# 13x13 convolution by row differences: nesting the differences twice on 64-row strips

### What does this kernel compute?

```python
# x: (16, 64, 192, 192) f32;  per image, v = group_norm(x), groups of 2 channels
F_att, F_idt = v[:, :16], v[:, 16:]
k = gelu(mean(F_att) @ w1.T + b1) @ w2.T + b2            # a 3x3 filter per image and channel
out_dk = depthwise_conv3x3(F_att, k)
out_lk = conv(F_att, lk_filter)                          # 16 -> 16 channels, 13x13, padding 6
out = einsum(concat(out_lk + out_dk, F_idt), fusion_w) + fusion_b   # 1x1, 64 -> 64 channels
return x + out
```

### What does the change do?

Strips of the nested form are 64 rows high: three per image, six in all, of which five are nested. Of each row-difference group (JAB, JA, JB) differences are taken once more between blocks of rows (P0, P1, with the plain middle term PS), so that a strip is 3 x 9 = 27 products of 192 columns with 4 weight blocks each. The first 64 rows of the first image stay direct, as two halves of 32 rows. The special pairing of two half-empty weight blocks (`zq`, `wq`) goes. The nested weights need more sums (nine slots in place of three), of which the ones that depend on the image are made again for the second image, on GpSimd between its differences. `z_f` is single, `xr` has 8 slots instead of 10, the residual rows are loaded in grains of two blocks, and four tiles of each image, instead of two and four, are loaded twice for the statistics.

```diff
-NR = 4
-NQ = 2 * NR
-ROWS = NQ * PH
+ROWS = 64
 T = H // ROWS
 S = B * T
-NP = NR * NW
+NB = ROWS // PH
+NS = NB // 4
+NP = NS * NW
+VR = 2 * NS + 1
+ZI = 2 * VR + 1
...
-R = 10
+R = 8
...
-EARLY = ((10, 11), (10, 11, 4, 5))
+EARLY = (8, 9, 10, 11)
...
-PRODUCTS = [(JAB, XS), (JAB, XE), (JAB, XO), (JA, XS), (JB, XS), (JA, XE), (JA, XO), (JB, XE), (JB, XO)]
-NK = len(PRODUCTS)
+GROUPS = (JAB, JA, JB)
+MEMBERS = ((PS, XS), (PS, XE), (PS, XO), (P0, XS), (P1, XS), (P0, XE), (P0, XO), (P1, XE), (P1, XO))
+NM = len(MEMBERS)
+NK = NM * len(GROUPS)
...
+FUSE_SPAN = {1: (13, NK), 2: (6, 22), 3: (6, 20), 4: (14, NK), 5: (5, 20)}
+OWN_SPAN = (22, NK)
...
+        def row_terms(jj):
+            if GROUPS[jj] == JAB:
+                return zx[:, :, 1:4 * NS - 2:4, :], zx[:, :, 3:4 * NS:4, :], zx[:, :, 5:4 * NS + 2:4, :]
+            v = zv[:, GROUPS[jj], :, :, :]
+            return v[:, :, 0:VR - 2:2, :], v[:, :, 1:VR - 1:2, :], v[:, :, 2:VR:2, :]
...
+            for s in range(1, S):                       # GpSimd
+                if s > 1:
+                    low(s - 1, 2)
+                columns(s)
+                steps(s, 0)
+                if s == T:
+                    mids_of_second()
+                    pair_sums(1)
+                rows(s, JA)
+                rows(s, JB)
+                low(s, 0)
+                if s == 1:
+                    parity_sums(0)
+                if s == T:
+                    whole_sums(1)
+                steps(s, 1)
+                low(s, 1)
+                steps(s, 2)
+                if s == T:
+                    parity_sums(1)
+            low(S - 1, 2)
...
+                    if k == 10:                         # ScalarE, in strip s after product k
+                        share(s, 1)
+                        if s < S - 1:
+                            high(s + 1, 0)
+                        if s == T - 1:
+                            mids_high_of(1, "AB")
+                    if k == 14 and s == T - 1:
+                        mids_high_of(1, "ABS")
...
+                    if s == T - 1 and k == 13:          # VectorE
+                        mids_low_of(1, "AB")
+                    if s == T - 1 and k == 17:
+                        mids_low_of(1, "ABS")
...
+            sp.wait_ge(static_low, 7)                   # SyncE, at the start
+            for n in range(5, 8):
+                load_x(n)
+            load_raw(sp, 2)
+            for n in range(8, TILES):
+                load_x(n)
...
+            def multiply(s, k):                         # TensorE
+                j, (p, e), ring = GROUPS[k // NM], MEMBERS[k % NM], ring_of(s, k // NM)
+                dst = product(s, k).rearrange("p (r n) -> p r n", r=NS)
+                for m in (0, 1, -1, 2):
                     n0, n1 = max(0, -m), min(NW, MW - m)
...
                     for n, (w, z) in enumerate(((hi, z_a), (hi, z_b), (lo, z_a))):
+                        ins = nc.tensor.matmul(dst[:, :, n0:n1], w, z, start=(m == 0 and n == 0), stop=(m == 2 and n == 2))
```

More of the change, by code:

```diff
@@ L60 @@
 TPS = ROWS // TROWS
-R = 10
+UNITS = TA * TPS
+R = 8
 STORES = 4
-EARLY = ((10, 11), (10, 11, 4, 5))
-LOADS = [(b, i, early) for b in range(B) for early, tiles in ((True, EARLY[b]), (False, range(TILES))) for i in tiles]
+GRAINS = 3
+GRAIN = 2 * HALF
+EARLY = (8, 9, 10, 11)
+LOADS = [(b, i, early) for b in range(B) for early, tiles in ((True, EARLY), (False, range(TILES))) for i in tiles]
 XIDT = 2 * IDT
@@ L101, with slot, mids_count, done_count @@
 NTAP = 2 * 2 * 2 * NPOS
-def mids_order(image):
-    return (JAB, JA, JB) if image else (JA, JB, JAB)
-def pair_done(s, k):
-    return NK * s + 1 + max(other for other in range(NK) if other // PAIR == k // PAIR)
+def slot(j, p):
+    return 2 * j + p if p < PS else 2 * 3 + j
+MIDS = {0: ("A", "B", "AB", "ABS", "S"), 1: ("AB", "ABS", "A", "S", "B")}
+def mids_count(image, what):
+    return len(MIDS[0]) * image + MIDS[image].index(what) + 1
+def done_count(s, k):
+    return 3 * DIRECT + NK * (s - 1) + k + 1
+def pair_done(s, k):
+    return done_count(s, min(NK - 1, k // PAIR * PAIR + PAIR - 1))
+def joined(k):
+    return k - (1 if k >= NM and k % NM < 3 else 0)
+JOINS = joined(NK - 1)
+JOINED_DIRECT = 4 * DIRECT
+def join_count(s, k):
+    return JOINED_DIRECT + JOINS * (s - 1) + joined(k)
+def placed_count(s, n):
+    return 4 * s + n
 def fusions(s):
-    first = sum(FUSE_STEP[p % T] for p in range(1, s))
     after = [[] for _ in range(NK)]
[L118 to L123, removed]
-    return after
[L127 to L135, removed]
+    k0, k1 = FUSE_SPAN[s]
+    for at in range(UNITS):
+        after[k0 + at * (k1 - k0) // UNITS].append((s - 1, at))
+    if s == S - 1:
+        k0, k1 = OWN_SPAN
+        for at in range(UNITS // 2):
+            after[k0 + at * (k1 - k0) // (UNITS // 2)].append((s, at))
+    return after
+LAST_BLOCKS = (0, 2, 1, 3)
+def unit_at(s, at):
+    return divmod(at, TA) if s < S - 1 else (at % TPS, LAST_BLOCKS[at // TPS])
 def load_of(i):
@@ L339, in chunk @@
         def chunk(image, k):
[L340 to L354, removed]
+            return work[:, CPIX * (k % 2):CPIX * (k % 2) + CPIX] if image else first[:, CPIX * k:CPIX * k + CPIX]
@@ L356, in load_chunk, with rows_of @@
         def load_chunk(eng, image, k):
[L358 to L361, removed]
+            if image and k < 2:
+                eng.wait_ge(mids_low, mids_count(0, "S"))
+            if image and k >= 2:
+                eng.wait_ge(att_stat, CHUNKS + k - 1)
             eng.dma_start(chunk(image, k), att_v[image, k, 0:ATT].rearrange("c g n -> (c g) n")).then_inc(att_loaded[k], 16)
-        def rows_of(t):
-            j0 = NQ * t - 1
+        def rows_of(t, blocks):
+            j0 = blocks * t - 1
@@ L380, in load_raw @@
             for h in halves:
-                i0, n = rows_of(t)[h]
-                p0 = NQ * t - 1 + i0 - (1 - h)
+                i0, n = rows_of(t, blocks)[h]
+                p0 = blocks * t - 1 + i0 - (1 - h)
                 for l in range(2):
                     at = 32 * h + 16 * l
[L385 to L390, removed]
@@ L396, in bank_of, with group_count, step_of, direct @@
+        def group_count(s, jj):
+            return len(GROUPS) * (s - 1) + jj + 1
+        def step_of(s, jj):
+            return (len(GROUPS) * (s - 1) + jj) % 2
+        def direct(z, d):
+            return z[:, d, :, :, :, :].rearrange("p j e r n -> p (j e r n)")[:, 0:3 * DI * MW].rearrange("p (e i n) -> p e i n", e=3, i=DI)
+        def direct_bank(d, e):
+            return fus[:, 0, 0:2 * NP] if (d, e) == (1, XO) else conv[:, 3 * d + (XS, XE, XO).index(e), 0:2 * NP]
         def bank_of(g):
-            return g % FUS_BANKS if g < NQ * (S - 1) else (g - NQ * (S - 1)) % (FUS_BANKS + 1)
+            tail = UNITS * S - UNITS // 2
+            return g % FUS_BANKS if g < tail else (g - tail) % (FUS_BANKS + 1)
@@ L404, in fused, with grain_of, wait_tiles, place_direct_at @@
             return fus[:, bank_of(g), 0:HALF] if bank_of(g) < FUS_BANKS else conv[:, 0, 0:HALF]
-        def place_at(s, q, g):
+        def grain_of(g):
+            return rest[:, g // 2 % GRAINS, HALF * (g % 2):HALF * (g % 2) + HALF]
+        def wait_tiles(eng, s, n):
+            n0 = load_of(TPS * s)
+            for m in range(n0, n0 + n):
+                eng.wait_ge(x_loaded[m % R], load_count(m))
+        def place_direct_at(d, q, g):
+            n = load_of(TPS // DIRECT * d) % R
+            tiles = xr[XIDT:128, n:n + TPS // DIRECT, :].rearrange("p s (a l n o) -> p (s a) l n o", a=TA, l=2, o=4)
+            col = 2 * (g // 2)
+            return (tiles[:, q:TPS // DIRECT * TA:2, g % 2, :, col:col + 2],
+                    y[32 * g:32 * g + 32, q, d, :, :].rearrange("p (r n) e -> p r n e", r=DR))
+        def place_at(s, q, u, g):
             n = load_of(TPS * s) % R
-            tiles = xr[XIDT:128, n:n + TPS, :].rearrange("p s (a l n o) -> p (s a) l n o", a=TA, l=2, o=4)
+            tiles = xr[XIDT:128, n:n + TPS, :].rearrange("p s (a l n o) -> p s a l n o", a=TA, l=2, o=4)
             col = 2 * (g // 2)
-            return (tiles[:, q:TPS * TA:2, g % 2, :, col:col + 2],
-                    y[32 * g:32 * g + 32, q, :, :].rearrange("p (r n) e -> p r n e", r=NR))
-        def wait_tiles(eng, s):
-            n = load_of(TPS * s)
-            for m in range(n, n + TPS):
-                eng.wait_ge(x_loaded[m % R], load_count(m))
-        def of_vector(s, g):
-            return s == S - 1 and g % 2 == 1
+            return (tiles[:, :, 2 * u + q, g % 2, :, col:col + 2],
+                    y[32 * g:32 * g + 32, q, u, :, :].rearrange("p (r n) e -> p r n e", r=NS))
+        def of_vector(s, q, g):
+            return s == S - 1 and q == 1 and g % 2 == 1
+        def last_store(eng, at, pair, done, parts):
+            image, n = (S - 1) // T, load_of(TPS * (S - 1)) % R
+            a = LAST_BLOCKS[at // TPS]
+            p0 = NB * ((S - 1) % T) + TA * 2 * pair + a
```

(170 more changed lines are left out.)

900 lines of the change are left out of this document (403 added, 497 removed).

### What did one profiled run look like?

One profiled execution on the slowest core, in us unless ns is written; L12 is line 12 of the kernel. 1 busy time (PEld: TensorE's weight loads), 2 busy tenths in 40 slices (PEclk: granted clock), 3 DMA queues, 4 the chain that ended last, 5 costly groups with the idle time before them and its releaser, 6 DMA issues.

```text
span 332.1 us, 6675 instructions; the slowest of 8 cores (328.5 to 332.1 us)
## 1 busy us (share of the span) xinstructions
PE 294.6 (89%) x2584; PEld 239.8 (72%) x2584; DVE 203.1 (61%) x410; ACT 193.4 (58%) x238; POOL 137.3 (41%) x87
## 2 busy tenths in 40 slices
PE   0125999999979889999999999999999999999992
PEld 0022555557967867986888988999888889889871
DVE  2768989999667166464568797722652552552563
ACT  1029948794587674880893983877948546031020
POOL 4030107875254717598327627537175335000000
PEclk9999999999999999999999999999999999999999
DMA  7999999699165893589689989895047744444446
GB/s 160 293 293 173 173 201 244 127 218 147 48 152 130 182 237 90 157 174 225 190 204 176 293 199 169 248 201 83 2 120 191 189 121 120 118 121 120 118 118 192
DMA packets 42544, 55.78 MB, mean 168 GB/s; under 512 B 4496, under 2 KB 40464, under 8 KB 42512
## 3 DMA queue, kind: packets, MB, share of 16 engines
q1 hardware_dynamic: 41264, 53.78, 72.6%
q10 hardware_dynamic: 1248, 1.57, 1.8%
HBM read 36.46 MB, written 18.87 MB: 167 GB/s over the span
## 4 chain that ended last, share of the span: by engine, by line
PE 70%; DMA 8%; ACT 6%; DVE 5%; POOL 5%; issue 3%; SPq 3%; DVEq 0%; ACTq 0%
PE conv L1232 41%; PE fus L1304 14%; PE conv L1258 12%; DMA xr<-in_x 4%; DMA rest<-in_x 3%; POOL z_lo L566 3%; PE fus L1258 2%; ACT z_f L640 2%; DMA out<-xr 1%; POOL zd L532 1%; ACT zx L649 1%; DVE xr L1015 1%; DVE a_stats L844 1%; ACT z_hi L691 1%; SPq L385 1%
## 5 line engine op out<-in xcount | busy, mean ns | idle before, releaser
L1232 PE MATMUL conv<-z_lo,w_hi 128*128 128x192 f16 (+1 forms) x660 | 163.2, 247 | 0.0
L1232 PE MATMUL conv<-z_hi,w_lo 128*128 128x192 f16 (+1 forms) x660 | 163.2, 247 | 0.0
L1232 PE MATMUL conv<-z_hi,w_hi 128*128 128x192 f16 (+1 forms) x660 | 163.1, 247 | 0.0
L709 ACT ACTIVATE xr<-y 32x384 f32<-32x384 f32 x92 | 50.6, 550 | 72.4 <-DVE y L993 70.1
L1304 PE MATMUL fus<-xr,wx 128*128 128x384 f32 x188 | 72.4, 497 | 5.9 <-DVE xr L1015 5.7
L1232 PEld LDWEIGHTS conv<-z_lo,w_hi 128*128 128x128 f16 x660 | 64.4, 98 | 12.2 <-issue 12.1
L1015 DVE SCALAR_TENSOR_TENSOR xr<-fus,bias,rest 128x384 f32<-128x384 f32 x94 | 56.6, 613 | 26.3 <-PE fus L1304 22.2
L1232 PEld LDWEIGHTS conv<-z_hi,w_hi 128*128 128x128 f16 x660 | 64.8, 98 | 7.2
L1232 PEld LDWEIGHTS conv<-z_hi,w_lo 128*128 128x128 f16 x660 | 64.4, 98 | 0.0
L640 ACT ACTIVATE z_f<-z_f,shf,scl 64x2112 f32<-64x2112 f32 (+2 forms) x28 | 46.3, 1667 | 0.3
L851 DVE BATCH_NORM_STATS2 x_stats<-xr 96x6 f32<-96x512 f32 x72 | 44.1, 673 | 2.9 <-DMA xr<-in_x 2.9
(11 more groups left out here) (139 smaller groups left out, 308.8 us busy)
## 6 DMA issues: line engine op xcount, KB each, us to landing
xr<-in_x SPq DMA_DIRECT2D x60, 288.0 KB, 8.9
out<-xr SPq DMA_DIRECT2D x44, 288.0 KB, 3.7
rest<-in_x SPq DMA_DIRECT2D x48, 96.0 KB, 2.9
out<-xr SPq DMA_DIRECT2D x44, 96.0 KB, 3.6
z_f<-in_x SPq DMA_DIRECT2D x28, 132.0 KB, 9.3
xr<-in_x SPq DMA_DIRECT2D x6, 384.0 KB, 10.8
att_in<-in_x SPq DMA_DIRECT2D x6, 384.0 KB, 10.5
xr<-in_wbase SPq DMA_DIRECT2D x1, 1024.0 KB, 13.5
```

The source lines that it names most:

```text
L709: last = nc.scalar.activation(dst, src, ACT.Copy)
L1232: ins = nc.tensor.matmul(dst[:, :, n0:n1], w, z, start=(first and i == 0 and n == 0), stop=(last and i == len(some) - 1 and n == 2))
```

### How fast was the old version?

| | |
|---|---|
| time, median of 3 | 332.68 us (332.18 to 333.1) |
| profiled execution, slowest core | 332.1 us span, cores 328.5 to 332.1 us |
| granted TensorE clock | 0.996 to 0.999 on every core |
| PE busy | 294.6 us (89%), 2584 matmuls |
| DVE / ACT / POOL busy | 203.1 / 193.4 / 137.3 us |
| chain of waits that ended last | PE 70%, DMA 8%, ACT 6%, DVE 5%, POOL 5% |
| DMA | 55.78 MB, mean 168 GB/s |
| VectorE's product joins (line 993) | 0.41 us for 192 columns (60 of them), 0.615 us for 384 (20) |
| VectorE's last step of a block (line 1015) | 0.613 us each, 94 records |

### What did the forecast say?

TensorE was taken to bound the nested strips: 332.7 us less 37.9 us of saved matmuls gives 294.8 us, some of which comes back as waits (about 10 us for weights, 3 us at the start); likeliest 307 us, between 297 and 321 us.

### Faster or slower?

Change in run time: +23.3%.

The changed kernel takes 411.39 us (median; the kernel before 332.89 us beside it), a ratio of 1.233 with a 95% interval of 1.228 to 1.238: 78.5 us slower, where 25.7 us faster was forecast.

The account below looks back on a forecast made before the run.

Parts of the forecast that it names:

- 90 matmuls fewer per 64 rows at 0.084 us, 37.9 us in all: Nested strips on TensorE: 324 matmuls instead of 2 x 207 per 64 rows, saving 7.6 us in each of five strips.
- GpSimd needs 31 us a strip, "which fits": GpSimd per 64-row strip: columns 6 us, rows 6, second differences 8, low parts 11.5, against TensorE's 38 us.
- TensorE stands about 10 us for the second image's weights: Third strip: pair sums come some 30 us in, next sums near 41 us; VectorE and ScalarE wait in order.
- About 3 us at the start, for seven tiles loaded late and their statistics: Start: seven tiles (4 MB) load after the last static weights, some 25 us; the second direct half's join waits for their statistics.
- VectorE has 13 us of joins and sums a strip: VectorE per strip: 24 joins and two added sums take about 13 us, so it stays below TensorE.
- The way to be slower that was named: Nested strips: with 8 slots, loads, stores and weight sums set about 46 us a strip, ending at 338 us; slower had chance 0.05.

### Why was the prediction wrong?

The forecast was 307 us, in a range of 297 to 321 us; the kernel took 411.4 us. The main cause is that TensorE no longer has its inputs and free buffers in time. The work that prepares later strips and the second image (ScalarE's and GpSimd's z, new weights, statistics) stands in the same in-order queues as the joins and evacuations that TensorE waits for. With the second image's preparation left out, and the edge rows and SyncE's loads moved, the kernel took 370.9 us; with no z made for strips 2 to 5 either (their raw rows not loaded, nothing normalised, no differences), 332.7 us, and TensorE ran strips 2 to 4 in 38 to 42.5 us. The sum with the saving and without any wait was 294.8 us; of the 116.6 us between it and the measured time, 40.5 us belong to the first group and 38.2 us to the second. That the single `z_f`, the fewer slots of `xr` and the lead of one strip instead of two half as long are what made this work hurt is argued from the waits; none of the three was put back by itself.

- **90 matmuls fewer per 64 rows at 0.084 us, 37.9 us in all.** Held. 1,620 matmuls of this form ran instead of 2,070, and the last strip, beside which little is prepared, took 43.8 us for 43.4 us by the sum.
- **GpSimd needs 31 us a strip, "which fits".** The size held: columns, rows, second differences and low parts took 157 us in five strips, 31.4 us each. The conclusion was the step that failed. Busy time below the strip's time does not say that a result comes in time, nor that the others are left alone: VectorE stood 13.3 us for GpSimd's columns and TensorE 17.7 us with it, GpSimd stood 106 us for ScalarE's high parts while ScalarE stood 69 us for products and 38 us for GpSimd. The first four nested strips took 52.6 to 75.6 us instead of 38 us. This chain through three queues was not laid out strip by strip in the forecast.
- **TensorE stands about 10 us for the second image's weights.** The mechanism (in-order waits in the third strip) was right and the size low: leaving those weights out gave 15.4 us. The pair sums came 38 us into that strip instead of 30 us, behind a wait of 7.0 us for the base weights' load, and the next sums at 52 us instead of 41 us. The second image's statistics and the zeroing of edge rows were not priced at all; zeroing the edge rows later, alone, gave 9.8 us and took 13 us off one gap.
- **About 3 us at the start, for seven tiles loaded late and their statistics.** Measured 11.3 us until the first nested strip, and then 8.6 us in it for the first image's statistics, which is what was named. The 11.3 us are something else: 5.4 us of waiting for the strip's z, 4.3 us for the low parts of a weight that came late behind GpSimd's sums, and slow matmuls behind that gap (granted clock 0.58 and 0.73 from 45 to 55 us). The load's own sum was also off, as 4 MB at 180 to 208 GB/s are 19 to 22 us and not 25. With all later preparation left out that first strip still started 12.5 us late and took 58.7 us instead of 38 us, together 33 of the 37.9 us that remained.
- **VectorE has 13 us of joins and sums a strip.** Measured 80.4 us in five strips, 16.1 us each: the joins took 10.4 us a strip, and the 20 common sums 1.45 us each instead of the 0.53 us they need when GpSimd is idle. Cutting them short gave 7.8 us. Each of two such sums ended 0.4 to 0.5 us behind the end of a GpSimd instruction that was running or started beside it. The Trainium skill, page "SBUF — State Buffer", section "SBUF: two separate sides", says that VectorE with two SBUF inputs and a GpSimd instruction that reads SBUF take turns at a shared pair of ports, one blocking the other for a whole instruction; the 1.05 us and 4.9 us for the same two sums agree.
- **The clock.** Not in the forecast. In the profiled execution the granted clock was low behind the gaps and back at 1.00 in the stretches without, and by an estimate it stretched TensorE's work by 26.5 us. Most of that goes when the gaps go: with no z made, the clock was 0.94 to 0.97, and 1.00 in two of the three strips 2 to 4. It is not a follower in every run, though. With the edge rows moved it was 0.81 for long stretches without a gap; but two executions of that kernel, one at 0.88 to 0.90 and one at 0.85 to 0.86, took 400.4 and 402.0 us, so the lower clock cost it little.
- **The way to be slower that was named** (loads, stores and weight sums at 46 us a strip, 338 us) pointed to the right side with a chance of 0.05. The first four strips took 52.6 to 75.6 us. Loading residual rows once only gave 7.0 us, and issuing the raw rows later 1.6 us; the z and the queues were the larger part.

What stays open: how the 38 us of z divide among ScalarE's bunched placements and normalising, GpSimd's low parts, the ports and the raw rows' loads; and whether a second `z_f` would give them back.

### What carries over to other kernels?

A saving on the bounding engine holds only if every hand-over keeps its lead: when a change makes stages twice as long, leaves fewer buffers between them and adds small jobs to in-order queues, write down for each wait when its releaser ends in program order, not whether each engine's sum is below the bound. Look in a queue for an instruction that serves a later stage ahead of those that serve the present one; one such wait of 13 us on VectorE, with two slow sums behind it, stopped TensorE for 17.7 us. And find one stretch without the side work, here the last strip: it tells at once whether the new form or its surroundings is slow.

### What did the runs show of the hardware?

- A VectorE sum of two SBUF operands of 384 columns took 0.53 us with GpSimd idle and up to 3.3 us beside it (median of all 20 1.47), and one of nine columns 3.04 us instead of 0.17, ending with the GpSimd instruction that ran beside it. Joins that read one operand from PSUM took 0.41 us for 192 columns before and after.
- Behind a gap of 17.7 us matmuls ran 0.16 us apart instead of 0.084: the granted clock was 0.50, 1.2 GHz instead of 2.4.
- With the edge rows moved, the eight cores of the profiled run had mean clocks of 0.85 to 0.86, with long stretches at 0.81 in which TensorE was busy throughout; the kernel before was as busy at 1.00. Core 0 of that run, then the slowest core of the kernel before, in windows:

```profile
270.00:290.00 20.00, 20.00 (x171) 17.66 (x170) 15.70 (x30) 10.37 (x8) 6.91 (x4) 0.81 0.86 194
```

```profile
280.00:300.00 20.00, 20.00 (x183) 16.80 (x181) 9.47 (x18) 4.51 (x9) 0.00 (x0) 1.00 0.39 102
```

The Trainium skill, page "TensorE: Matmul & The Clock Gate", section "Seeing it yourself", tells of a third state at 13/16 when several cores of a die run dense matmuls; the 0.81 is that ratio, but the kernel before, dense on all eight cores, does not show it. Why one kernel gets it and the other does not stays open.
